# Gelu written back into its PSUM bank, with the high and low parts taken from there

**Trace summary.** The page is one execution under the profiler, slowest core; times in us unless marked ns, Lnnn a source line. Parts: engine busy times, 40 slices in busy tenths (PEclk is TensorE's granted clock), DMA queues, the critical chain, the costliest instruction groups (busy, mean ns, idle before and its releaser), DMA issues.

```text
span 183.8 us, 3538 instructions; the slowest of 8 cores (180.8 to 183.8 us)
## 1 busy us (share of the span) xinstructions
PE 172.0 (94%) x1308; PEld 166.2 (90%) x1308; DVE 150.4 (82%) x228; ACT 131.2 (71%) x222; POOL 105.8 (58%) x79
## 2 busy tenths in 40 slices
PE   7578999999997799999998999999999999989994
PEld 7587999899997799999997999878999999979993
DVE  1277889989999789989999999778279999689541
ACT  3069699699789368899987699174059979598830
POOL 3079997999339999059996160010049920299500
PEclk9969999999999699999999999999699999999999
DMA  5898999999544984573745666130007761300011
GB/s 116 235 306 219 356 324 290 323 380 292 164 121 94 262 271 131 153 200 111 219 133 185 164 204 182 68 119 0 0 0 203 211 203 76 113 1 4 0 57 57
DMA packets 9793, 30.09 MB, mean 164 GB/s; under 512 B 1632, under 2 KB 2544, under 8 KB 9776
## 3 DMA queue, kind: packets, MB, share of 16 engines
q1 hardware_dynamic: 9776, 29.86, 54.0%
HBM read 29.27 MB, written 0.52 MB: 162 GB/s over the span
## 4 chain that ended last, share of the span: by engine, by line
PE 36%; POOL 27%; issue 20%; DVE 13%; ACT 1%; POOLq 0%; DVEq 0%; ACTq 0%
PE ACC L978 12%; PE G L950 7%; POOL XT L375 7%; PE CONV L993 6%; PE CONV L950 5%; DVE W1l L681 4%; POOL P L441 3%; POOL RS L365 3%; POOL Xl L400 3%; POOL Xh L394 3%; DVE Hl L685 3%; POOL XN L390 2%; POOL W1C L410 2%; PE STAT L978 2%; POOL W2l L426 1%
## 5 line engine op out<-in xcount | busy, mean ns | idle before, releaser
L685 DVE TENSOR_TENSOR Hl<-HR,Hh 128x512 fp32r<-128x512 f32 x48 | 40.1, 839 | 4.5 <-ACT Hh L511 4.5
L365 POOL TENSOR_TENSOR RS<-VE,half 128x1 f32<-128x1 f32 (+1 forms) x8 | 8.6, 1077 | 55.9 <-DVE VE L625 55.9
L375 POOL TENSOR_SCALAR XT<-XT,BT 128x256 f32<-128x256 f32 x20 | 35.0, 1760 | 0.0
L681 DVE TENSOR_TENSOR W1l<-RAWW,W1h 128x1024 fp32r<-128x1024 f32 x23 | 33.0, 1439 | 2.3 <-ACT W1h L463 2.0
L681 DVE TENSOR_TENSOR W2l<-RAWW,W2h 128x1024 fp32r<-128x1024 f32 x23 | 29.1, 1267 | 3.1 <-ACT W2h L463 3.1
L978 PE MATMUL ACC<-Hl,W2h 128*128 128x256 f32 x184 | 31.0, 287 | 0.5 <-DVE Hl L685 0.4
L511 ACT ACTIVATE Hh<-HR 128x512 fp32r<-128x512 f32 x48 | 30.2, 629 | 1.5 <-PE STAT L978 0.6
L978 PE MATMUL ACC<-Hh,W2h 128*128 128x256 f32 x184 | 30.5, 285 | 0.3 <-DVE W2l L681 0.3
L978 PE MATMUL ACC<-Hh,W2l 128*128 128x256 f32 x184 | 30.4, 284 | 0.0
L978 PEld LDWEIGHTS ACC<-Hl,W2h 128*128 128x128 f32 x184 | 25.8, 191 | 1.2 <-DVE Hl L685 1.1
L978 PEld LDWEIGHTS ACC<-Hh,W2h 128*128 128x128 f32 x184 | 25.8, 191 | 0.5 <-DVE W2l L681 0.5
(11 more groups left out here) (97 smaller groups left out, 306.7 us busy)
## 6 DMA issues: line engine op xcount, KB each, us to landing
RAWW<-w SPq DMA_DIRECT2D x47, 512.0 KB, 4.6
XT<-x SPq DMA_DIRECT2D x3, 512.0 KB, 11.7
P<-cw_band SPq DMA_DIRECT2D x3, 512.0 KB, 10.5
XT<-x SPq DMA_DIRECT2D x2, 256.0 KB, 3.2
RAWW<-w SPq DMA_DIRECT2D x2, 256.0 KB, 7.0
XT<-cw_edge SPq DMA_DIRECT2D x1, 288.0 KB, 4.0
out<-XT SPq DMA_DIRECT2D x1, 256.0 KB, 2.0
out<-XT SPq DMA_DIRECT2D x2, 128.0 KB, 1.8
```

The costliest lines, as they stand in the source:

```text
L365: nc.gpsimd.tensor_tensor(RS[:, s], VE[:, s], half[:, s], ALU.pow).then_inc(rs_done, 1)
L375: nc.gpsimd.tensor_scalar(at, at, BT2[:, E, c:c + 1], None, ALU.add).then_inc(biased, 1)
L681: nc.vector.tensor_tensor(dst, src, high.bitcast(F32), ALU.subtract).then_inc(wlo, 1)
L685: nc.vector.tensor_tensor(Hl[:, u % RING], HR[:, u % 2], Hh[:, u % RING].bitcast(F32), ALU.subtract).then_inc(hlo, 1)
```

**Old kernel.**

- median of 3 runs: 184.99 us (184.61 to 185.68)
- profiled execution, slowest core: span 183.8 us
- cores of the profiled execution: 180.8 to 183.8 us
- granted TensorE clock, median of each die: 0.972 and 0.972
- TensorE busy: 172.0 us (94%)
- VectorE busy: 150.4 us (82%)
- ScalarE busy: 131.2 us (71%)
- GpSimd busy: 105.8 us (58%)

**Reference program.**

```python
x = x + _L0_conv_ref(_gn(x), ...)   # per channel: gelu(x @ w1 + b1) @ w2 + b2, 256 -> 1024 -> 256, tanh gelu
x = x + _L1_conv_ref(_gn(x), ...)   # 3x3 convolution, 8 -> 8 channels, weights binarised
x = x + _L2_conv_ref(_gn(x), ...)   # as the first, other weights
x = x + _L3_conv_ref(_gn(x), ...)   # as the first, exact gelu
```

**Change tried.** The gelu's output goes to the PSUM bank that it reads. The copy to Hh and the subtraction to Hl read that bank, HR is gone, and with it ScalarE's wait for the low part two units back. TensorE takes a bank again once the low part of its last unit is done, where it was once the gelu was done.

```diff
-        HR = sb("HR", [PART, 2, BANK])
...
             def gelu(u):
                 E, j = divmod(u, UPE)
                 act.wait_ge(g1_done, u + 1)
-                wait(act, hlo, u - 1)
...
-                    nc.scalar.activation(HR[:, u % 2, own], FIRST[u % BANKS][:, own], f, bias=bias[:, t:t + 1],
-                                         scale=scale).then_inc(gelu_done, 1)
+                    at = FIRST[u % BANKS][:, own]
+                    nc.scalar.activation(at, at, f, bias=bias[:, t:t + 1], scale=scale).then_inc(gelu_done, 1)
...
-                nc.scalar.activation(Hh[:, u % RING], HR[:, u % 2], ACT.Copy).then_inc(hhi, 1)
+                nc.scalar.activation(Hh[:, u % RING], FIRST[u % BANKS][:], ACT.Copy).then_inc(hhi, 1)
...
             def h_lo(u):
                 dve.wait_ge(hhi, u + 1)
-                nc.vector.tensor_tensor(Hl[:, u % RING], HR[:, u % 2], Hh[:, u % RING].bitcast(F32), ALU.subtract
-                                        ).then_inc(hlo, 1)
+                nc.vector.tensor_tensor(Hl[:, u % RING], FIRST[u % BANKS][:], Hh[:, u % RING].bitcast(F32),
+                                        ALU.subtract).then_inc(hlo, 1)
...
             def g1(u, statistics_of=None):
-                wait(pe, gelu_done, TPU * (u - BANKS + 1))
+                wait(pe, hlo, u - BANKS + 1)
...
             pe.wait_ge(signs, len(band_pieces) + len(edge_pieces))
-            pe.wait_ge(gelu_done, TPU * UPE * C)
+            pe.wait_ge(hlo, UPE * C)
```

**After the run.** The edit saved 2.6% of the run time.

The changed kernel takes 179.44 us (median of 4 runs, 179.04 to 180.79) against 184.80 us for the kernel before (4 runs, 183.60 to 185.68): ratio 0.9741, 95% interval 0.9689 to 0.9792. It is 5.4 us faster, where 3.6 us were forecast.

A forecast was written before the change was run, and what follows sets the result against it. TensorE, busy 172.0 of 183.8 us, was taken as the bound; only its waits could be won. The wait for Xl (0.9), the clock (1.7) and half the Xh and W1l waits gave 3.6 us: 185.0 to 181.4, range 178.8 to 184.8.

The forecast's parts named there:

- The low part falls to 0.69 us, 7 us of VectorE in all: VectorE's Hl, given one PSUM operand like the evictions, falls from a mean of 0.84 to 0.69 us: 48 x 0.15 = 7 us.
- ScalarE's wait for the low part is slack: The change removes ScalarE's wait for Hl (5.7 us, nine times), but ScalarE sets no end.
- TensorE's new wait, for the low part before it takes a bank again, costs nothing: The first product's new waits on hlo cost nothing; that unit's second product, earlier in TensorE's order, already waited for that Hl.
- ScalarE's instructions keep their times: On ScalarE, gelu and copy keep their sizes, so their times were taken as unchanged.
- GpSimd's Xl gets shorter: GpSimd's Xl, 1.29 to 2.07 us for the same work, was among the GpSimd neighbours of Hl expected to shorten.
- The wait for Xl: TensorE's wait for GpSimd's Xl, between 60.0 and 61.3 us, goes or shrinks (0.9 us).
- The lowered clock between 61 and 65 us is worth 1.7 us: TensorE's clock stays up for the 3.7 us at 0.54 that followed its wait for Xl, worth 1.7 us.
- The waits for Xh (1.0 us) and for W1l in pass 11 (1.0 us) shrink by half: TensorE's waits for Xh (1.0 us) and for W1l at 165 us (1.0 us) shrink by half.

**Why the prediction was right, and where its sum was off.**

The main cause of the measured gain of 5.4 us (184.80 to 179.44) is the one forecast: VectorE's low part of the hidden layer takes one operand from PSUM in place of SBUF, and VectorE and GpSimd stop holding each other up. The kernel before with that operand alone read from the PSUM bank (the value ahead of the gelu, so its low part is not a correct one), and nothing of ScalarE's changed, gained 4.5 us. The changed kernel with that operand alone read from SBUF again (a tile of zeros) lost all of the gain: 182.6 us, against 182.5 before and 177.7 to 178.0 in the two kernels tried with the operand in PSUM (cores 0 to 3 of one chip).

The time is won where GpSimd prepares the input of the next pass. Before, GpSimd's short instruction RS (the reciprocal deviation) was held through VectorE's W1l and the low part behind it, 2.23 us; Xh then started 0.15 us too late, behind the next W1l, and took 2.24 us. After, RS took 1.63 us, Xh started 0.44 us ahead of that W1l and took 0.76 us. These times stand on all 8 cores, and TensorE's waits of 1.0 us for Xh and 0.9 us for Xl went on all 8. With the change in that pass alone they went too, and with the change everywhere else they stayed.

The Trainium skill, SBUF — State Buffer, "Who interferes with whom", says that a VectorE instruction with at most one SBUF input, outside certain fast modes, does not contend with GpSimd. The trace agrees: with one SBUF operand all 48 low parts took 671 to 693 ns; with two they took 674 to 1777 ns. The same section of the Trainium skill says that a VectorE instruction with two SBUF inputs contends with a GpSimd instruction that reads SBUF. The trace agrees, and adds how long it can last: GpSimd's Xh of 0.76 us took 2.25 us, through two such VectorE instructions in a row.

Point by point:

- **The low part falls to 0.69 us, 7 us of VectorE in all.** It fell from 0.839 to 0.683 us on the mean of 48; 7.5 us.
- **ScalarE's wait for the low part is slack.** Right: with four buffers of HR it went from 5.7 to 0.7 us and the time stayed (182.6 against 182.5 us); put back into the changed kernel it cost nothing that shows (177.7 us, against 182.5 for the kernel before).
- **TensorE's new wait, for the low part before it takes a bank again, costs nothing.** Right: no wait of the first product on the low part appears on any core.
- **ScalarE's instructions keep their times.** Missed by little: gelu 469 to 446 ns, copy 629 to 597 ns. The Trainium skill, ScalarE: Activation LUTs, "Step-by-step: what each stage is for", says that ScalarE writes to PSUM faster than to SBUF; the trace agrees for the gelu, by 23 ns. Nothing of this is seen in the time: with ScalarE's cheaper instructions but the low part's operand in SBUF the gain was gone.
- **GpSimd's Xl gets shorter.** Wrong as a step. Xl went from a mean of 1.68 to 1.82 us, and stayed at 2.05 and 2.07 us before pass 4, as it meets VectorE's split of the weights, whose operands are both still in SBUF. The wait for Xl went since Xl starts sooner, by the shorter RS and Xh.
- **The lowered clock between 61 and 65 us is worth 1.7 us.** Mis-sized. The term was read from the slowest core alone. Only two of the eight cores before had a clock of 0.5 there; from pass 3 to pass 7 these two took 51.9 us and the other six 50.0 to 50.4. On the mean of the cores the term is near 0.4 us (1.7 x 2/8). The metric is the slowest core, though, and in the profiled execution that was one of the two; how much more than 0.4 us of this its time holds, no run separates.
- **The waits for Xh (1.0 us) and for W1l in pass 11 (1.0 us) shrink by half.** Mis-sized. Both went whole, on every core: 2.0 in place of 1.0 us, less 0.2 us that TensorE now waits for Xl where it waited for W1l.
- **Left out of the sum:** VectorE's backlog in passes 4 to 7. Near 99 us TensorE waited for the statistics of the next channels, 0.70 us on all eight cores before and on none after; and from pass 4 to pass 7 the kernel took 1.5 us less, of which about 0.3 us is the lowered clock of the two cores above.

So the place and the cause were right, and the terms of the sum were not: the lowered clock counted 1.7 us that six of eight cores never had, and the waits for Xh and W1l were counted half and VectorE's backlog not at all. The errors went in opposite directions and in part made up for each other. The forecast of 181.4 us was 2.0 us too high, within its range of 178.8 to 184.8.

The gain is local. With the change made in the four units of pass 3 alone, whose low parts fall on GpSimd's normalisation of the next channel, the kernel gained 2.5 us (184.65 to 182.17); with it made in the other 44 units it gained 3.3 us (to 181.37).

What stays open: how the 3.3 us of the other units divide. In the trace of the kernel with pass 3 left as before, pass 4 to 7 took 1.2 us less than in the kernel before and pass 8 to 11 took 0.8 us less. The 0.9 us less in the stretch of the convolution mixes with a clock that was lowered between 120 and 130 us on 6 of 8 cores before, on 5 of 8 in the changed kernel and on 3 of 8 in that one. It was not tried apart. The waits that went (3.4 us) and the 0.4 us of the clock make 3.8 of the 5.4 us; no run puts the rest down to a place.

**What to carry to other kernels.**

When VectorE and GpSimd share a stretch, look for VectorE instructions with two SBUF operands whose longest time is far above their median, and give one operand a home in PSUM where the data is there already. Follow the dependent chain of GpSimd through that stretch rather than the last link that TensorE waits for: a link that frees up 0.6 us early can start the next one ahead of VectorE's instruction and out of the collision, as Xh here, and a small shift of the rhythm can do the same for one core by luck. And before a lowered clock goes into a sum, look whether the other cores have it.

**What the runs showed of the hardware.**

- A GpSimd instruction that started 0.15 us behind the first of two VectorE instructions in a row, each with two SBUF operands, lasted through both: Xh took 2.25 us in place of 0.76, and ended 0.56 us after the second. The records of the two VectorE instructions overlap by 0.08 us. Where Xh started 0.44 us ahead of the same VectorE instruction, it took 0.76 us, and VectorE's took 1.39 us in place of 1.24 (all eight cores, before and after).
- Even RS, two elements per partition, took 2.23 us on all eight cores where W1l and then an Hl with two SBUF operands ran, and 1.63 us where that Hl had one operand in PSUM. On one core it took 1.63 us although both of that Hl's operands were in SBUF, so the second hold is not certain.
- A low part with a PSUM operand costs VectorE no more than one from SBUF: medians 680 and 688 ns against 686 ns.
- A gap of about 1 us in TensorE's work before pass 4 was followed by a granted clock of 0.5 for 3.4 us on two of eight cores and by none on the other six, with the same waits of 1.0 and 0.9 us.
